# The last normalisation of a decoder layer: three tiles' row statistics on ScalarE, the last scaling on VectorE, stores in the order done

## What was changed

ScalarE forms sum and sum of squared deviations of tiles 0, 1 and 2 in two passes with an accumulator (the passes' full outputs go to `picked`, which is no longer needed). GpSimd turns them into minus mean, variance, its root and the bias, and its roots of tiles 3 to 7 stand behind and between these. VectorE chooses tiles 0 to 3 one after the other, keeps the statistics of tiles 3 to 7, picks tile t just before it chooses it, calls `finish` one tile earlier in its list than before, and scales tile 7 itself. ScalarE scales the others, and stores go out in the order 3, 0, 4, 1, 2, 5, 6, 7.

```diff
+        h_q, h_v = sem("h_q"), sem("h_v")
+        ACT_TILES = (0, 1, 2)
+        STORES = (3, 0, 4, 1, 2, 5, 6, 7)
         XB = (0, 1, 2, 3, 1, 3, 4, 3)
         KB = (6, 5, 5)
         DB = (0, 1, 0, 4, 3, 5, 2, 1)
@@ -409,8 +413,11 @@
             slot(U - 3, G2 - 1, 1)
 
             out_v = out.rearrange("(t p) n -> t p n", p=P)
-            for t in range(T):
-                sp.wait_ge(f_y, t + 1)
+            for n, t in enumerate(STORES):
+                if t == T - 1:
+                    sp.wait_ge(f_xn, T + 1)
+                else:
+                    sp.wait_ge(f_y, n + 1)
                 sp.dma_start(out_v[t], res[:, t, :]).then_inc(d_out, 16)
             sp.wait_ge(d_out, 16 * T)
 
@@ -1181,10 +1188,30 @@
             x3_high(7)
             dots_copy(2)
             dots_exp(2)
-            for t in range(T):
-                act.wait_ge(f_nm, t + 1)
+            def tile_sum(t):
+                act.wait_ge(f_r, t + 1)
+                act.activation(picked[t], res[:, t, :], ACT.Identity, accum_out=sums[:, t:t + 1]).then_inc(h_s, 1)
+
+            def tile_squares(t):
+                act.wait_ge(h_m, t + 1)
+                act.activation(picked[t], res[:, t, :], ACT.Square, bias=nmean[:, t:t + 1], scale=1.0,
+                               accum_out=var8[:, t:t + 1]).then_inc(h_q, 1)
+
+            def scaled(t):
+                if t in ACT_TILES:
+                    act.wait_ge(h_v, 3 * t + 3)
+                else:
+                    act.wait_ge(f_nm, t - len(ACT_TILES) + 1)
                 act.activation(res[:, t, :], res[:, t, :], ACT.Identity, bias=nmean[:, t:t + 1],
                                scale=rstd8[:, t:t + 1]).then_inc(f_y, 1)
+
+            for t in ACT_TILES:
+                tile_sum(t)
+            for t in ACT_TILES:
+                tile_squares(t)
+            for t in STORES:
+                if t != T - 1:
+                    scaled(t)
 
 
         @block.gpsimd
@@ -1368,8 +1395,22 @@
             normalise(U - 1)
             root(6, 6)
             root(7, 7)
-            for t in range(T):
-                root(t, T + t)
+            first = len(ACT_TILES)
+
+            for t in ACT_TILES:
+                pool.wait_ge(h_s, t + 1)
+                pool.tensor_scalar(nmean[:, t:t + 1], sums[:, t:t + 1], -1.0 / E, None, ALU.mult).then_inc(h_m, 1)
+            for t in ACT_TILES:
+                pool.wait_ge(h_q, t + 1)
+                pool.tensor_scalar(var8[:, t:t + 1], var8[:, t:t + 1], 1.0 / E, EPS, ALU.mult, ALU.add).then_inc(h_v, 1)
+                pool.wait_ge(h_v, 3 * t + 1)
+                pool.tensor_tensor(rstd8[:, t:t + 1], var8[:, t:t + 1], half8[:, 0:1], ALU.pow).then_inc(h_v, 1)
+                pool.wait_ge(h_v, 3 * t + 2)
+                pool.tensor_tensor(nmean[:, t:t + 1], nmean[:, t:t + 1], rstd8[:, t:t + 1], ALU.mult).then_inc(h_v, 1)
+                if t >= 1:
+                    root(t + 2, T + t + 2 - first)
+            for t in range(first + 2, T):
+                root(t, T + t - first)
 
 
         @block.vector
@@ -1850,24 +1891,27 @@
                 hold()
                 dve.copy_predicated(res[:, t, :], row_i, picked[t]).then_inc(f_r, 1)
 
-            def finish(t):
-                dve.wait_ge(f_pow, T + t + 1)
+            def finish(t, n):
+                dve.wait_ge(f_pow, T + n + 1)
                 dve.tensor_scalar(nmean[:, t:t + 1], mv8[:, 2 * t:2 * t + 1], rstd8[:, t:t + 1], -1.0,
                                   ALU.mult, ALU.mult).then_inc(f_nm, 1)
 
-            picks = {2: 4, 4: 5, 5: 6, 6: 7}
-            for t in range(T):
+            for t in ACT_TILES:
                 choose(t)
-                if t in picks:
-                    pick(picks[t])
-                if t >= 1:
-                    aggregate(t - 1, T + t - 1)
+            first = len(ACT_TILES)
+            for t in range(first, T):
+                if t > first:
+                    pick(t)
+                choose(t)
+                if t > first:
+                    aggregate(t - 1, T + t - 1 - first)
                 bn_tile(t, T + t)
-                if t >= 2:
-                    finish(t - 2)
-            aggregate(T - 1, 2 * T - 1)
-            finish(T - 2)
-            finish(T - 1)
+                if t > first:
+                    finish(t - 1, t - 1 - first)
+            aggregate(T - 1, T + T - 1 - first)
+            dve.wait_ge(f_pow, T + T - first)
+            dve.tensor_scalar(res[:, T - 1, :], res[:, T - 1, :], mv8[:, 2 * T - 2:2 * T - 1], rstd8[:, T - 1:T],
+                              ALU.subtract, ALU.mult).then_inc(f_xn, 1)
```

More of the change, by code:

```diff
@@ L174, in decoder_layer @@
         neg2 = small[:, 240:241]
+        sums = small[:, 244:252]
         def psum(name, n=512):
@@ L230, in decoder_layer @@
             sem(n) for n in ("f_wT", "f_wh", "f_wl", "f_st", "f_var", "f_pow", "f_xn", "f_hit"))
-        f_sel, f_m, f_r, f_nm = sem("f_sel"), sem("f_m"), sem("f_r"), sem("f_nm")
-        f_xT, f_xh, f_xl, f_dots, f_dense, f_dn = (
-            sem(n) for n in ("f_xT", "f_xh", "f_xl", "f_dots", "f_dense", "f_dn"))
+        f_sel, h_m, f_r, f_nm = sem("f_sel"), sem("h_m"), sem("f_r"), sem("f_nm")
+        f_xT, f_xh, f_xl, f_dots, f_dense, h_s = (
+            sem(n) for n in ("f_xT", "f_xh", "f_xl", "f_dots", "f_dense", "h_s"))
         f_half, f_halfc, f_nm8, f_ps = sem("f_half"), sem("f_halfc"), sem("f_nm8"), sem("f_ps")
```

## The program it belongs to

```python
def _layernorm(x, eps=1e-05):
    m = jnp.mean(x, axis=-1, keepdims=True)
    v = jnp.var(x, axis=-1, keepdims=True)
    return (x - m) / jnp.sqrt(v + eps)

def _L0_ffn_ref(x, weight, bias, centroids, assignments):
    dots = softmax(x @ centroids.T / 0.1, axis=-1)
    hits = dots > 0.01
    query_sel = jnp.any(hits, axis=1)
    cluster_sel = jnp.any(hits, axis=0)
    row_sel = cluster_sel[assignments]
    dense = x @ weight.T + bias
    return jnp.where(query_sel[:, None] & row_sel[None, :], dense, 0)

x = _layernorm(x + attention(x))
x = _layernorm(x + cross_attention(x, ctx))
x = _layernorm(x + _L0_ffn_ref(x, ...))
```

## The kernel as it stood

| what | us |
|---|---|
| time, median of 3 runs | 824.31 (824.14 to 825.51) |
| the profiled execution's own time | 824.27 |
| its span | 822.5 |
| PE busy | 765.3 (93%) |
| DVE busy | 623.6 (76%) |
| ACT busy | 319.4 (39%) |
| POOL busy | 391.8 (48%) |

### One profiled run, no edit

The page is one execution under the profiler, slowest core; times in us unless marked ns, Lnnn a source line. Parts: engine busy times, 40 slices in busy tenths (PEclk is TensorE's granted clock), DMA queues, the critical chain, the costliest instruction groups (busy, mean ns, idle before and its releaser), DMA issues.

```text
span 822.5 us, 15514 instructions
## 1 busy us (share of the span) xinstructions
PE 765.3 (93%) x5520; PEld 691.1 (84%) x5520; DVE 623.6 (76%) x1179; ACT 319.4 (39%) x669; POOL 391.8 (48%) x415
## 2 busy tenths in 40 slices
PE   3689999989899999999999999999999999998894
PEld 2677777779899998999999899999989999997773
DVE  4678888877887777678677767767776777788767
ACT  4455555562443323333332333333232333324313
POOL 7566666664544354444445444544444454443102
PEclk9899999999999999999999999999999999999998
DMA  9500004012333222123322212322221322131002
GB/s 256 124 18 17 16 16 118 3 55 52 85 104 96 52 78 78 27 58 84 87 51 77 77 26 66 84 79 51 77 77 26 75 82 73 45 84 27 1 1 103
DMA packets 104048, 53.50 MB, mean 65 GB/s; under 512 B 80208, under 2 KB 89552, under 8 KB 104016
## 3 DMA queue, kind: packets, MB, share of 16 engines
q1 hardware_dynamic: 103184, 51.51, 24.0%
q10 hardware_dynamic: 576, 1.05, 0.4%
q0 software_dynamic: 256, 0.52, 0.2%
HBM read 32.62 MB, written 2.10 MB: 42 GB/s over the span
## 4 chain that ended last, share of the span: by engine, by line
PE 70%; DVE 15%; issue 8%; POOL 3%; ACT 2%; DMA 1%; SPq 1%; DVEq 0%; ACTq 0%; POOLq 0%
PE bank L424 30%; PE bank L651 18%; PE s_bank L665 4%; DVE arena_r L1379 4%; PE bank L474 2%; PE s_bank L667 2%; PE bank L635 2%; PE bank L498 2%; DVE small L1467 2%; DVE arena_f L1461 1%; PE s_bank L635 1%; POOL arena_f L1295 1%; PE s_bank L498 1%; DMA arena_f<-in_L_attn_Wo 1%; PE bank L618 1%
## 5 line engine op out<-in xcount | busy, mean ns | idle before, releaser
L424 PE MATMUL bank<-arena_r 128*128 128x256 f32 (+1 forms) x2496 | 334.6, 290 | 2.8 <-DVE arena_r L1379 2.0
L424 PEld LDWEIGHTS bank<-arena_r 128*128 128x128 f32 x2496 | 313.3, 191 | 14.3 <-issue 2.4
L885 ACT ACTIVATE arena_r<-bank 128x256 fp32r<-128x256 f32 (+2 forms) x250 | 105.4, 459 | 227.7 <-PE bank L618 98.1
L651 PE MATMUL bank<-arena_r 128*128 128x512 f32 x768 | 191.5, 398 | 0.0
L651 PEld LDWEIGHTS bank<-arena_r 128*128 128x128 f32 x768 | 139.7, 189 | 27.3 <-DVE arena_r L1379 0.6
L1379 DVE TENSOR_TENSOR arena_r<-bank,arena_r 128x256 fp32r<-128x256 f32 (+2 forms) x218 | 100.3, 487 | 57.8 <-ACT arena_r L885 57.6
L885 ACT ACTIVATE arena_r<-arena_f 128x512 fp32r<-128x512 f32 (+2 forms) x178 | 103.8, 637 | 85.6 <-DMA arena_f<-arena_f 71.5
L1379 DVE TENSOR_TENSOR arena_r<-arena_f,arena_r 128x512 fp32r<-128x512 f32 (+1 forms) x114 | 115.9, 1030 | 19.1 <-ACT arena_r L885 19.0
L1262 POOL TENSOR_TENSOR arena_f<-arena_f 128x256 f32<-128x256 f32 x64 | 54.2, 846 | 91.6 <-DVE arena_f L1539 91.5
L1290 POOL TENSOR_TENSOR arena_f<-arena_f,small 128x512 f32<-128x512 f32 x32 | 33.4, 1044 | 109.9 <-DVE small L1602 109.9
L1295 POOL TENSOR_TENSOR arena_f<-arena_f,small 128x512 f32<-128x512 f32 x32 | 44.0, 1375 | 64.7 <-DVE small L1608 64.7
(11 more groups left out here) (147 smaller groups left out, 1065.2 us busy)
## 6 DMA issues: line engine op xcount, KB each, us to landing
arena_f<-arena_f SPq DMA_DIRECT2D x128, 128.0 KB, 2.5
arena_f<-in_L_xattn_Wq SPq DMA_DIRECT2D x8, 1024.0 KB, 5.5
arena_f<-in_L_xattn_Wo SPq DMA_DIRECT2D x8, 1024.0 KB, 5.5
arena_f<-in_x SPq DMA_DIRECT2D x8, 256.0 KB, 2.9
arena_f<-in_x SPq DMA_DIRECT2D x1, 2048.0 KB, 15.4
arena_f<-in_L_xattn_Wk SPq DMA_DIRECT2D x8, 256.0 KB, 3.0
arena_f<-in_L_xattn_Wv SPq DMA_DIRECT2D x8, 256.0 KB, 3.3
arena_f<-in_ctx SPq DMA_DIRECT2D x8, 256.0 KB, 3.1
```

Of the source, the lines that this page charges most:

```text
L424: mm = pe.matmul(bank, lhs(a, c), rhs(b, c), start=(c == 0 and n == 0), stop=(c == chunks - 1 and n == 2))
L651: mm = pe.matmul(BO2[i][:], at2[a][:, h, i * P:(i + 1) * P], w2o_s[b][:, h, :], start=(h == 0 and n == 0), stop=(h == HG - 1 and n == 2))
L885: act.activation(dst, src, ACT.Copy).then_inc(done, 1)
```

## Timing with the edit

New time over old: 0.9973, so close to no change.

| what | before | after |
|---|---|---|
| time, median of 9 runs each, us | 824.56 (822.26 to 825.73) | 822.50 (820.41 to 823.46) |
| ratio of the times | 1 | 0.9973, 95% interval 0.9961 to 0.9986 |
| span of the profiled execution, us | 822.5 | 821.4 |
| DVE / ACT / POOL busy, us | 623.6 / 319.4 / 391.8 | 621.4 / 322.9 / 393.9 |
| first choose starts, us | 801.23 | 802.42 |

The change makes the kernel faster by 0.27%, 1.2 to 3.2 us by the interval. So the tail is counted from VectorE's first choose, and there the last store is issued 1.6 us earlier (16.5 us after it against 18.1).

The account below looks back on a forecast made before the run. VectorE's list bounds the tail: alone it would end at 816.8 us, 2.5 us less, but a 1.8 to 2.8 us wait for GpSimd puts the last store at 818.6 to 819.7 instead of 819.3; predicted 824.0 us, range 822.3 to 825.2.

Parts of the forecast that it names:

- one term: VectorE's wait for GpSimd's root of tile 3: 1.8 to 2.8 us, putting the last store at 818.6 to 819.7 us.
- within 0.2%: Whole kernel: time stays within 0.2% of the kernel before; chance 0.65.
- faster by over 0.2%: Whole kernel: the change makes it faster by more than 0.2%; chance 0.24.
- the path: Tail from about 800 us: VectorE's ordered work on eight tiles limits; dense products come from PE on another queue.
- the list without a stall: VectorE alone in the tail: rounds grow from 2.3 to about 2.65 us, end at 816.8 us, 2.5 us less.
- where the gain would be lost: GpSimd's queue: root of tile 3 stands behind two ScalarE tiles' small operations, and VectorE, wanting it at 807.2, stands still.
- the size of that stall: VectorE waiting for root of tile 3: 1.8 to 2.8 us, as seven GpSimd operations end at 808.9 to 810.0.
- The strongest way to the other side: GpSimd's new operations cost the power or more, delaying root of tile 4: end 1.7 us or more later, 826.0; slower 0.11.

## Looking back

### Why the prediction was right in its mechanism and too late by one term

Measured: 822.5 us after the change, against 824.56 before in the same runs (ratio 0.9973, 0.9961 to 0.9986). The forecast was 824.0 us in a range of 822.3 to 825.2, with "within 0.2%" as the likeliest case at 0.65 and "faster by over 0.2%" at 0.24. The time lies in the range by 0.2 us only: the forecast was 0.3 us below the 824.31 us on record then, and the kernel came out 2.1 us below the kernel before. The median is in the second likeliest case, and the interval of the ratio reaches into the likeliest. That the range held it is in part luck: the kernel with the same tail and its stores in the order of the tiles took 822.26 us, just under the range.

**The main cause.** The tail of this kernel is as long as VectorE's list from the first choose (the copy of the selected values over the residual) to the last tile's root (GpSimd's power -1/2 of the variance), plus what follows that root, and the change shortened the list by 0.97 us and what follows by 0.63 us. The last store is issued 16.5 us after the first choose instead of 18.1. With the three tiles' statistics on ScalarE but tile 7 scaled by ScalarE as before, the last store went at 17.0 us and the ratio was 0.9976 (0.9966 to 0.9987); with the scaling of tile 7 on VectorE alone it went at 17.8 us and the ratio was 0.9984 (0.9974 to 0.9994). So in the traces the statistics are worth 1.1 us and the last scaling 0.3 to 0.5. With the stores put back in the order of the tiles the last one still went at 16.5 us: their order gave nothing.

**Right: the path.** The forecast took VectorE's list as the limit and TensorE's products as none. When the stalls were taken out, by moving the roots of tiles 3 and 4 ahead in GpSimd's list, the picks of tiles 6 and 7 (dense times row selection plus residual) came earlier with them and had no idle time ahead of them.

**Right: the list without a stall, in its size; its reason in part.** It said that a round from pick to pick grows from 2.3 to 2.65 us because pick, choose and statistics of one tile wait for each other: measured 2.65 us (812.01 to 814.66). Of the 0.34 us that a round grew, the choose that waits for its pick takes 0.23 (0.88 us from start to start against 0.65). The statistics, with two small operations between them and the choose, do not wait. Another 0.08 us is the small operation after the statistics (`finish`), which now waits for its own tile's root, and the forecast did not name that. No run put the picks back between other tiles' chooses, so this split is read from the rows and not tested. It placed the last scaling's end 15.6 us after the first choose if nothing held VectorE (816.8 - 801.23): with the roots of tiles 3 and 4 both moved ahead it was 15.7 us.

**Right: where the gain would be lost.** It said that the root of tile 3, behind two ScalarE tiles' operations in GpSimd's list, would hold VectorE up. It did: VectorE stood still for 0.82 us before its small operation for tile 3. With that root moved ahead alone the stall went from 0.82 us to nothing and came back as 0.54 us at tile 4; with both roots ahead it was gone and the last store went at 15.7 us.

**Wrong: the size of that stall.** The forecast was 1.8 to 2.8 us, enough to eat the whole gain, and it was 0.82 us. Two sizes made it, both too large at its upper end.
- ScalarE's passes with an accumulator were put at 0.9 us. The trace has the sums 0.64 us apart (803.83, 804.47) and the squares 0.72 us apart (805.16, 805.88), as the reading of the accumulator (0.19 us) is overlapped by the next pass. GpSimd could go on behind the three sums and the first squares 3.6 us after the first choose (806.06 - 802.42), where the forecast had 4.5 us (805.7 - 801.23).
- GpSimd's small operations were put at nearly 0.6 us each, from the 0.55 us of the power and the 0.65 us of a plain operation on 128 columns. At 0.6 us the seven operations to the end of the root of tile 3 are 4.2 us, the upper end of the forecast; its lower end, 808.9, takes 0.46 us each, and it gives no reason for that (808.9 less the 807.2 at which VectorE wants the root is also 1.7 us and not 1.8). They took 3.1 us (806.06 to 809.16), 0.44 us each. By their starts (807.56, 807.84, 808.47, 808.61) a scalar operation takes 0.28 us, the power 0.63 us and a product 0.14 us, so the three for one tile take 1.05 us and not 1.8. The first of the products took 0.58 us to the next start (806.98 to 807.56), and the reason for that is open. The Trainium skill, Perfetto Trace Analysis, section GPSIMD Engine Instruction, says to time such operations by the spacing of their starts, as the reported span is unreliable. This trace agrees: the second product shows 0.19 us, and the next operation starts 0.14 us after that product's start.

In all that is 1.0 to 2.0 us of stall too much in the forecast; at its upper end 0.9 us are ScalarE's and 1.1 us GpSimd's. The term put the last store 17.4 to 18.5 us after the first choose (818.6 and 819.7 less 801.23), and it went at 16.5.

**The strongest way to the other side** was 826.0 us, outside the range that went with it, by GpSimd's operations costing as much as the power or more and holding root of tile 4 back too. They cost less, but for one product (0.58 us), and VectorE's small operation for tile 4 had no idle time before it.

**What the traces do not settle.** The last store is issued 1.6 us earlier and the medians differ by 2.1 us; 1.6 us lies in the interval of 1.2 to 3.2. Against 27 more runs of the kernel before, the kernel with the same tail and its stores in the order of the tiles was 1.5 us faster by the medians (822.26 against 823.74), so the 0.5 us that are left can be scatter. But the profile of the kernel before also ends later behind its last store: 3.1 us (822.5 - 819.35) against 2.4 to 2.8 in all the others. There an instruction fetch stands at about 821.3 us, after the last data and before the end of the span; the DMA queue view from 820.5 us on shows it for the kernel before:

```profile
q14 instruction: 1, 0.01, 0.9%
```

No profile of the others has one between the last store's data and the end of the span; that of the kernel with the last scaling alone on VectorE has one about 1 us after the end. Whether that fetch sets the end, and whether it comes in every execution of the kernel before, was not tried.

### What to carry to other kernels

When work is moved from the limiting engine to two idle ones, the limiting engine loses part of the gain wherever it waits for a queue that now holds the new work. Put the result that it waits for ahead of the operations whose results nobody waits for yet: here the roots of tiles 3 and 4 ahead were worth 0.8 us in the trace, and the root of tile 3 alone 0.3 us, as the stall came back one tile later.

Setting a tile's pick right before its own choose, and its `finish` right behind its root, made a round a third of a microsecond longer here (2.31 to 2.65 us), so a list is read by its rounds and not by the sum of its instructions.

The end of such a chain is shortened by letting the engine that waits for the last statistic do the last scaling itself, if the other engine's last tile is done early enough that its store is not still ahead in the queue.

### What the runs showed of the hardware that was not expected

- The tail starts at different times in profiled executions of kernels with the same code ahead of it: the first choose was at 801.2 us before, 802.4 after, and 801.0 to 802.1 in the others. Part of it seems to be there at 40 us: from 30 to 40 us TensorE had 53 matmuls before and 44 after, at a granted clock of 1.00 before and of 0.66 in the mean after. From 34 to 36 us it was busy all the time in both, with 12 matmuls at 1.00 (2.4 GHz) before and 7 at 0.50 (1.2 GHz) after; from 30 to 34 us it had been busy 2.6 us in both. The rows are views of stretches, and the number after the busy columns is the clock, then DMA share and GB/s. The kernel before:

```profile
30.00:40.00 10.00, 7.03 (x53) 5.81 (x51) 9.29 (x18) 4.38 (x9) 8.18 (x9) 1.00 0.46 107
34.00:36.00 2.00, 2.00 (x12) 1.62 (x11) 1.93 (x4) 0.66 (x2) 2.00 (x3) 1.00 0.52 109
```

The kernel after:

```profile
30.00:40.00 10.00, 8.63 (x44) 7.10 (x43) 8.40 (x15) 3.68 (x7) 7.64 (x8) 0.66 0.44 102
34.00:36.00 2.00, 2.00 (x7) 1.55 (x7) 1.93 (x5) 1.21 (x3) 1.65 (x3) 0.50 0.27 59
```

  Of the seven kernels' profiles the three with 0.66 from 30 to 40 us (after, the last scaling alone on VectorE, and root of tile 3 early) have their first choose at 801.75 to 802.42 us, the four with 1.00 at 801.01 to 801.37. Why the clock differed there is not shown. The runs of one kernel spread over 3 us (820.41 to 823.46), more than what the change moves.
- Two finished tiles 0.06 us apart cost the second store 0.3 us: in the kernel with the last scaling alone on VectorE it was done 17.5 us after the first choose and its store was issued at 17.8. Its sync queue issued the other tile's store from 819.17 us on for 0.33 us, and this one from 819.55.
